# A tile's tower spread over three quarters of the next tile, and the Gram step and the turn of the sums moved

**Profiler page.** One profiled execution on the slowest core, in us unless ns is written; L12 is line 12 of the kernel. 1 busy time (PEld: TensorE's weight loads), 2 busy tenths in 40 slices (PEclk: granted clock), 3 DMA queues, 4 the chain that ended last, 5 costly groups with the idle time before them and its releaser, 6 DMA issues.

```text
span 958.9 us, 24603 instructions
## 1 busy us (share of the span) xinstructions
PE 788.9 (82%) x10048; PEld 552.6 (58%) x10048; DVE 605.2 (63%) x547; ACT 600.3 (63%) x1250; POOL 589.5 (61%) x628
## 2 busy tenths in 40 slices
PE   0025487989899998989899988999898999999996
PEld 0002355657575766666576756666574767676765
DVE  2026277585858586785849584867858495959630
ACT  0013166785858685876858574867757585868672
POOL 6777777777777777575776767576757757200000
PEclk9997788999999999999999999999999899999999
DMA  4368688888888888888888887888888888878400
GB/s 152 44 136 205 133 206 175 211 190 208 214 188 231 177 220 179 216 182 210 199 200 225 186 221 168 222 187 214 182 205 201 190 219 176 239 176 228 142 2 1
DMA packets 193140, 174.02 MB, mean 181 GB/s; under 512 B 146618, under 2 KB 157620, under 8 KB 192900
## 3 DMA queue, kind: packets, MB, share of 16 engines
q1 hardware_dynamic: 172516, 162.05, 68.7%
q0 software_dynamic: 19968, 10.26, 7.1%
q10 hardware_dynamic: 544, 0.14, 0.1%
HBM read 157.14 MB, written 15.21 MB: 180 GB/s over the span
## 4 chain that ended last, share of the span: by engine, by line
PE 42%; DMA 19%; SPq 12%; DVE 8%; ACT 8%; issue 7%; POOL 4%; ACTq 0%; DVEq 0%
DMA array<-x_fields 19%; PE hidden_ps L443 17%; PE aux_ps L458 9%; SPq L208 6%; PE aux_ps L473 6%; SPq L199 6%; PE aux_ps L468 4%; POOL x_rows L237 4%; DVE array L268 3%; DVE pairs L268 3%; PE aux_ps L495 2%; ACT held_ps L308 2%; ACT gram_h L308 2%; ACT gram_x L308 2%; PE aux_ps L485 1%
## 5 line engine op out<-in xcount | busy, mean ns | idle before, releaser
L237 POOL DMA_INDIRECT x_rows<-in_tbl,ids_sb x624 | 589.3, 944 | 234.0 <-issue 187.2
L268 DVE TENSOR_TENSOR array<-held_ps,array 117x1024 f32<-117x1024 f32 (+1 forms) x320 | 377.8, 1214 | 263.0 <-ACT held_ps L308 247.8
L443 PE MATMUL hidden_ps<-array,w_pair 117*32 117x256 f32 (+1 forms) x5120 | 331.6, 387 | 71.1 <-DVE array L268 71.1
L308 ACT ACTIVATE held_ps<-array 117x1024 f32<-117x1024 f32 x192 | 195.9, 1021 | 153.2 <-DMA array<-x_fields 136.4
L443 PEld LDWEIGHTS hidden_ps<-array,w_pair 117*32 117x32 f32 (+1 forms) x5120 | 156.9, 111 | 180.5 <-issue 88.0
L458 PE MATMUL aux_ps<-x_diag,hx 128*128 128x160 f32 x1024 | 178.0, 318 | 60.5 <-DVE hx L276 57.8
L458 PEld LDWEIGHTS aux_ps<-x_diag,hx 128*128 128x128 f32 x1024 | 146.6, 194 | 115.5 <-DVE hx L276 73.7
L308 ACT ACTIVATE gram_h<-aux_ps 64x240 f32<-64x240 f32 (+1 forms) x384 | 131.0, 341 | 55.1 <-PE aux_ps L458 49.7
L268 DVE TENSOR_TENSOR pairs<-held_ps,array 117x1024 f32<-117x1024 f32 x128 | 155.2, 1213 | 8.3 <-DMA array<-x_fields 7.9
L443 PE MATMUL hidden_ps<-pairs,w_pair 117*32 117x256 f32 x2048 | 142.9, 387 | 0.9 <-DVE pairs L268 0.9
L308 ACT ACTIVATE gram_x<-aux_ps 64x240 f32<-64x240 f32 (+1 forms) x384 | 132.4, 345 | 4.5
(11 more groups left out here) (20 smaller groups left out, 162.9 us busy)
## 6 DMA issues: line engine op xcount, KB each, us to landing
array<-x_fields SPq DMA_DIRECT2D x896, 156.0 KB
x_rows<-in_tbl,ids_sb POOLq DMA_INDIRECT x624
x_fields<-x_rows SPq DMA_DIRECT2D x64, 104.0 KB
x_fields<-x_rows SPq DMA_DIRECT2D x64, 76.0 KB
x_fields<-x_rows SPq DMA_DIRECT2D x64, 52.0 KB
w_second<-in_w_pairs SPq DMA_DIRECT2D x1, 1280.0 KB
w_final<-in_w_final SPq DMA_DIRECT2D x1, 640.0 KB
wt<-in_w_top SPq DMA_DIRECT2D x1, 512.0 KB
```

The costliest lines, as they stand in the source:

```text
L237: pool.indirect_dma_start(out=x_rows[p][:, f * DIM:(f + 1) * DIM], out_offset=None, in_=tables[f], in_offset=bass.IndirectOffsetOnAxis(ap= ...
L268: nc.vector.tensor_tensor(bufs[into][0:rows, :], factor[0:rows, :], bufs[sbuf_m][0:rows, :], ALU.mult).then_inc(products, 1)
L308: return nc.scalar.activation(out, in_, ACT.Copy)
L443: last = nc.tensor.matmul(hidden_ps[n % 2][KTILE * g:KTILE * (g + 1), h * half:(h + 1) * half], w_pair[0:rows, c, h * KTILE:(h + 1) * KTIL ...
```

**Old kernel.**

| what | value |
|---|---|
| median of three runs | 968.28 us |
| the profiled execution's own time | 960.74 us |
| its span in the trace | 958.9 us |
| mean granted TensorE clock | 0.964 |
| TensorE matmuls busy | 788.9 us (82%) |
| VectorE busy | 605.2 us (63%) |
| ScalarE busy | 600.3 us (63%) |
| GpSimd busy | 589.5 us (61%) |
| one multiply of VectorE (L268), mean | 1.21 us, 448 of them |
| sums of one chunk on TensorE (L443), on the chain of waits | 1.00 us |
| first matmul's wait for its product, at the start | 64.5 us |
| DMA moved | 174.02 MB, mean 181 GB/s |

**Reference program.**

```python
def _cin_layer(h0, h, W):                       # Wr: W as (F0, Fi, K)
    return einsum('bid,bjd,ijk->bkd', h0, h, Wr)
e = stack([tbl_f[ids[:, f]] for f in range(39)], axis=1)     # 2048 x 39 x 32
conv1 = _cin_layer(e, e, W1)                    # K = 128
hidden1, final1 = conv1[:, :64, :], conv1[:, 64:, :]
conv2 = _cin_layer(e, hidden1, W2)              # K = 128
z = sum(concatenate([final1, conv2], axis=1), axis=2)        # 2048 x 192
h = concatenate([z, dense_ctx], axis=1)         # 2048 x 208
h = maximum(h @ W_top1 + b_top1, 0)             # 512
h = maximum(h @ W_top2 + b_top2, 0)             # 256
y = h @ W_top3                                  # 1
```

**Change tried.** The tower's four steps of a tile all lay in the second quarter of the next tile, behind chunks 0, 2, 4 and 6. Now z lies behind chunk 2 of its second quarter, top1 behind chunk 0 of the third, top2 and y behind chunks 0 and 2 of the fourth. The third Gram step moves from behind chunk 5 to behind chunk 6, VectorE's turn of the hidden sums from behind the fourth product to behind the second. In ScalarE's list the tower's copies move to the same quarters, all ahead of the factor copies of the quarter's middle, and the copy of the next factor 0 now comes before the first Gram copy instead of behind it.

```diff
-HIDDEN_TURN_AT = 3
-GRAM_AT = {3: (0, 1), 5: (2,)}
-TOP2_AT = 4
+HIDDEN_TURN_AT = 1
+
+TOWER_AT = {(1, 2): "z", (2, 0): "top1", (3, 0): "top2", (3, 2): "y"}
+GRAM_AT = {3: (0, 1), 6: (2,)}

-def ends_tile(n):
-    return n // QUARTERS - 1 if n % QUARTERS == 1 and n > 1 else None
+def tower_step(n, c):
+    tile, q = divmod(n - QUARTERS, QUARTERS)
+    return (TOWER_AT.get((q, c)), tile) if tile >= 0 else (None, None)
...
 # ScalarE, for every quarter n
                 if q % 2 == 0:
                     spread_x(t, q // 2, (0, 1))
-                if r is not None:
-                    take_z(r)
-                    take_top1(r)
+                if t and q == 1:
+                    take_z(t - 1)
+                if t and q == 2:
+                    take_top1(t - 1)
+                if t and q == 3:
+                    take_top2(t - 1)
+                    take_y(t - 1)
+                if ahead + 1 < TOTAL:
+                    hold(ahead + 1, 0)
                 if n:
                     take_gram(n - 1, 0)
-                if ahead + 1 < TOTAL:
-                    hold(ahead + 1, 0)
                 if n:
                     take_gram(n - 1, 1)
                 if ahead + 1 < TOTAL:
                     hold(ahead + 1, 1)
-                if r is not None:
-                    take_top2(r)
                 if n:
                     take_gram(n - 1, 2)
-                if r is not None:
-                    take_y(r)
...
 # TensorE, for every quarter n and chunk c
                     sum_products(n, c)
-                    if r is not None and c == 0:
+                    step, r = tower_step(n, c)
+                    if step == "z":
                         z_step(r)
-                    if r is not None and c == 2:
+                    if step == "top1":
                         top1_step(r)
+                    if step == "top2":
+                        top2_step(r)
+                    if step == "y":
+                        y_step(r)
                     if n:
                         for b in GRAM_AT.get(c, ()):
                             gram(n - 1, b)
-                    if r is not None and c == TOP2_AT:
-                        top2_step(r)
-                    if r is not None and c == 6:
-                        y_step(r)
```

More of the change, by code:

```diff
@@ L84, in number_aux_uses @@
     for n in range(TOTAL):
-        r = ends_tile(n)
         for c in range(CHUNKS):
-            if r is not None and c == 0:
-                tower(r, "z")
-            if r is not None and c == 2:
-                tower(r, "top1")
+            step, r = tower_step(n, c)
+            if step:
+                tower(r, step)
             if n and c in GRAM_AT:
                 order.extend(("gram", n - 1, b) for b in GRAM_AT[c])
-            if r is not None and c == TOP2_AT:
-                tower(r, "top2")
-            if r is not None and c == 6:
-                tower(r, "y")
     order.extend(("gram", TOTAL - 1, b) for b in range(len(GRAM_BLOCKS)))
@@ L299, in _ @@
                     turn_hidden(turned)
-                if n >= LEAD and ends_tile(n - LEAD) is not None:
-                    sum_z1(ends_tile(n - LEAD))
+                if n - LEAD > QUARTERS and (n - LEAD) % QUARTERS == 1:
+                    sum_z1((n - LEAD) // QUARTERS - 1)
             turn_hidden(TOTAL - 1)
```

**After the run.** The kernel now needs 2.8% more time.

The changed kernel takes 993.78 us (median of four runs, 992.08 to 997.61) against 967.51 us for the kernel before (a fourth run went into its median): 1.0282 times as long, 95% interval 1.0219 to 1.0345. It is slower by 2.8%, where a gain was forecast.

The account below looks back on a forecast made before the run. Past its start the kernel was taken to run on TensorE, losing time in two waits every tile. Gains of 35 and 16 us, less 13 us for loads, gave 968.3 - 51 + 13 = 930 us, between 903 and 957 us 8 times in 10.

Parts of the forecast that it names:

- the earlier turn of the sums closes TensorE's waits for it, 35 us: TensorE's Gram step waits for VectorE's sums, 57.8 us; a turn two multiplies earlier was to close most, gaining 35 us.
- a later z step half of its waits, 16 us: The tower's first step waits 33.1 us for ScalarE's last Gram copy; one more chunk's sums before it were to gain 16 us.
- the forecast net gain: Whole kernel: 51 us gained on TensorE's two waits, less 13 us given back to loads, from 968.3 to 930 us.
- ScalarE's earlier copy of the next factor is mostly off the path: ScalarE copies the next factor before the whole tower is done, easing part of VectorE's 247.8 us factor waits; counted as nothing.
- late loads take 13 us of the gain back: Transfers take as long with DMA engines busy 0.83 to 0.87 and ScalarE waiting 136.4 us for loads; 13 us given back.
- the strongest way to a slower kernel: ScalarE's load waits delay the first Gram copy and third Gram step, the earlier turn holds VectorE: 990 us; slower, chance 0.10.
- 47 us as the new wait: In the 990 us sum for a slower kernel, the part of ScalarE's remaining load waits reaching TensorE: 78 x 0.6 us.
- the 51 forecast: TensorE's two waits together: 35 us from the earlier turn and 16 us from the later tower start, before the give-back.
- The other half of that rival: In the 990 us case, the earlier turn also holds VectorE until the quarter's sums are done; slower by over 1%, chance 0.10.
- The clock of 0.88 that the prediction put beside a z step of 3.92 us: On TensorE, the tower step after the longer wait was said to take 3.92 us for 40 matmuls at granted clock 0.88.

**Why the prediction was wrong.**

The main cause of the measured slowdown: once a tile (128 samples, in four quarters), the load of the fourth quarter's arrays is issued behind 10 to 15 us of stores in SyncE's queue and lands 12 to 17 us after the tower's first step, z, begins. Before the change, TensorE had z, top1, two Gram steps and the start of top2 to do in that time. The change takes top1 and top2 out of that quarter and puts the factor copy, ScalarE's copy of a loaded array to PSUM, ahead of the first Gram copy in ScalarE's list. The factor copy waits for this load, and the Gram copy frees the bank of the third Gram step. ScalarE then waits for the load (7.90 us in one tile, 0.71 before), TensorE stands for its third Gram step (67.8 us in all after the start, 2.7 before), and runs on at the lower clock: 821.0 us busy instead of 788.9 for the same matmuls. With the stores of the later tiles' rows left out, the changed kernel took 896.9 us and the kernel before 939.2. How much the leaving of top1 and top2 adds is read from traces alone: no run put the tower back by itself.

- *That the earlier turn of the sums closes TensorE's waits for it, 35 us, and a later z step half of its waits, 16 us.* Both waits closed: the first by 35.4 us (57.8 to 6.8, less a wait of 15.6 at the start that stands on under another name), the second by 31.1 (33.1 to 2.0). That the earlier turn closed the first is not shown: with the turn alone put back in the changed kernel, that wait was 11.0 us. Without the later stores, where no wait of this size took their place, the change gained 42.3 us (5.2%); the forecast net gain was 38 us.
- *That ScalarE's earlier copy of the next factor is mostly off the path, so nothing is counted for it.* This is the step that failed. Putting the first Gram copy ahead of it again brought the ratio from 1.0282 to 1.0079 (967.7 us); moving it forward in the kernel before cost 1.7% by itself. The copy is early in the list, but the load it waits for is not early, and a queue in order passes that wait to whatever follows. By itself this is 2.0 of the 6.8 points between the forecast (930 of 968.3 us, 0.960) and the result.
- *That late loads take 13 us of the gain back, as the DMA engines were 0.83 to 0.87 busy.* Mis-sized by far, by the wrong measure, and the larger miss. Leaving the later stores out was worth 1.8% to the kernel before and 9.4% to the changed one (its ratio from 1.0282 to 0.9316). A share of busy DMA engines did not price it: the waits came at one load a tile, issued behind the stores. In the last tile, which has no stores ahead of that load, ScalarE did not wait for it.
- *That the strongest way to a slower kernel is this factor copy holding up the Gram copy and, through the banks, the third Gram step, 990 us.* That is what happened, at 993.8 us; it was given a chance of 0.10. That its figure came so close is partly luck: it took half of the gain as lost and 47 us as the new wait, whereas the waits closed by 66.5 us, more than the 51 forecast, the new one was 67.8 us, and the clock, which that sum left out, cost more still. The trace before held a reason for a larger chance: in five tiles of fifteen, the factor copy that now comes first waited for its load until 14.7 to 16.7 us after z began, and the tower that covered this time was about to leave. The other half of that rival, that the earlier turn holds VectorE, was of no account: VectorE did wait 50.7 us there, but with the turn put back the kernel took 987.2 us, a ratio of 1.0287 against 1.0282.
- The clock was left out of the sum. The waits that closed were many and mostly short; the new one comes once a tile and lasts 2.1 to 6.5 us. The idle time is nearly the same (170.0 and 174.8 us), yet the time rose by 36.9 us in the profiled executions, 32.1 of it busy time. The clock of 0.88 that the prediction put beside a z step of 3.92 us is that of 466 to 481 us, where another tile's z step lies; the step of 3.92 us is at 584 us.

Reordering ScalarE's copies only moved the wait: with one Gram copy ahead of the late factor copy TensorE waited at top1 (48.5 us), with two ahead of it at the second Gram step of the next quarter (47.6 us). Spreading the stores over four loads took the changed kernel to 0.988 of the time before. What of the stores' harm is their transfers and what their issue is open.

**What to carry to other kernels.**

Before work is moved out of a stage, look what arrives late in that stage and was covered by the work: the wait may have been short before only because of it. An engine that runs its list in order passes a late transfer on to everything behind the instruction that waits for it, so move such an instruction forward only if its data come early as well. And price a new wait with the clock behind it, not by its length alone.

**What the runs showed of the hardware.**

Nearly the same sum of idle time went with different clocks. In the kernel before, 170.0 us of it, past the start in waits of mostly under 2.9 us, went with a mean granted clock of 0.964; in the changed kernel, 174.8 us, with a wait of 2.1 to 6.5 us in each of fourteen tiles, went with 0.923. That the longer waits are the reason is argued from what follows them, as no run changed their length alone. In the changed kernel a wait of 5.15 us was followed by 10 us at a mean granted clock of 0.59. It isn't a matter of length alone: here are two of the changed kernel's Gram steps, the longer wait with four matmuls at the full speed of 0.81 us, the shorter with 1.43.

```profile
514.58 1.43 PE L453 MATMUL aux_ps<-x_diag,hx 128*128 128x160 f32 x4 [3.25 <-ACT gram_x L304]
...
793.14 0.81 PE L453 MATMUL aux_ps<-x_diag,hx 128*128 128x160 f32 x4 [3.91 <-ACT gram_x L304]
```
